# Loading the result rows of the last combination eight sequences ahead instead of two

### Which function is being tuned?

```
x = x + 0.5 * _L0_ffn_ref(_layernorm(x, axis=-1), ...)
x = x + _L0_attn_ref(_layernorm(x, axis=-1), ...)
x = x + 0.5 * _L0_ffn_ref(_layernorm(x, axis=-1), ...)
x = x + 0.5 * _L1_ffn_ref(_layernorm(x, axis=-1), ...)
x = x + _L1_attn_ref(_layernorm(x, axis=-1), ...)
x = x + 0.5 * _L1_ffn_ref(_layernorm(x, axis=-1), ...)
```

### What was edited?

The last combination gets a ring of its own, `Gl`, with eight slots for a sequence's rows (8192 float32 per partition), laid over the first part of the arena, and eight semaphores, one for each slot. SP issues the loads of sequences 0 to 7 at once, and after that the loads of s + 8 behind the store of s. A slot is reused once `s_cmb` of sequence s - 8 is raised. VectorE reads the rows from `Gl`. The other users of `fetch` and `G` keep two slots.

```diff
+LASTR = 8
+        Gl = view(0, LASTR * 2 * NT * D).rearrange("p (r k c d) -> p r k c d", r=LASTR, k=NT, c=2)
+        s_gla = [sem("last_rows_gathered%d" % k) for k in range(LASTR)]
+        def rows_of(f, s):
+            return Gl[:, s % LASTR] if f == 3 else G[:, s % 2]
+
         def rows_here(f, s):
+            if f == 3:
+                return s_gla[s % LASTR], 32 * (s // LASTR + 1)
             pair = f // 2 * SEQS // 2 + s // 2 + 1
             return (s_gat[s % 2], 32 * pair) if f % 2 else (s_gsl[s % 2], 16 * 2 * NT * pair)
...
-                if s >= 2:
-                    sp.wait_ge(s_cmb, nth(f, s - 2))
+                ring = LASTR if f == 3 else 2
+                if s >= ring:
+                    sp.wait_ge(s_cmb, nth(f, s - ring))
                 for c in range(2):
                     at = (c * SEQS + s) * T
-                    sp.dma_start(G[:, s % 2, :, c], Yt[at:at + T].rearrange("(k p) d -> p k d", p=P))\
-                      .then_inc(s_gat[s % 2], 16)
+                    sp.dma_start(rows_of(f, s)[:, :, c], Yt[at:at + T].rearrange("(k p) d -> p k d", p=P))\
+                      .then_inc(rows_here(f, s)[0], 16)
...
-            fetch(3, 0)
-            fetch(3, 1)
+            for s in range(LASTR):
+                fetch(3, s)
             for s in range(SEQS):
                 sp.wait_ge(s_cmb, nth(3, s))
                 sp.dma_start(ov[s], xr[:, s]).then_inc(s_out, 16)
-                if valid(s + 2):
-                    fetch(3, s + 2)
+                if valid(s + LASTR):
+                    fetch(3, s + LASTR)
...
-                        ins = vec.scalar_tensor_tensor(xr[:, s, k], G[:, s % 2, k, c], cw[:, s, c, k:k + 1], xr[:, s, k],
+                        ins = vec.scalar_tensor_tensor(xr[:, s, k], rows_of(f, s)[:, k, c], cw[:, s, c, k:k + 1], xr[:, s, k],
                                                        ALU.mult, ALU.add)
```

### What does the profiler show before the change?

How to read it: one execution, slowest core, us unless ns; L and a number is a source line. 1 busy time by engine, 2 the same in 40 slices (tenths; PEclk the granted TensorE clock), 3 DMA queues, 4 the chain that set the end, 5 groups by cost and what they waited for, 6 DMA issues and landing times.

```text
span 3206.8 us, 74414 instructions
## 1 busy us (share of the span) xinstructions
PE 2461.8 (77%) x24646; PEld 1580.8 (49%) x24646; DVE 2183.2 (68%) x6265; ACT 1621.6 (51%) x3370; POOL 1506.0 (47%) x1644
## 2 busy tenths in 40 slices
PE   2378859888989587723779579999999999958881
PEld 1266636666667466612668423333333333327770
DVE  3476757666666355566877578888888888836665
ACT  1245624444445255402457437666667667636660
POOL 4752054555443456556420364565566561135551
PEclk9989979899889689955889779999999999979995
DMA  7133222222222133232322111111111111012225
GB/s 162 55 93 105 87 83 65 68 68 70 58 63 62 36 104 107 72 93 83 91 86 83 51 57 47 37 45 51 38 45 51 38 41 42 13 44 73 71 73 167
DMA packets 250055, 222.86 MB, mean 69 GB/s; under 512 B 67078, under 2 KB 230668, under 8 KB 249164
## 3 DMA queue, kind: packets, MB, share of 16 engines
q1 hardware_dynamic: 216028, 148.82, 17.0%
q0 software_dynamic: 33664, 69.27, 7.1%
HBM read 114.00 MB, written 107.53 MB: 69 GB/s over the span
## 4 chain that ended last, share of the span: by engine, by line
PE 51%; DVE 14%; issue 12%; ACT 8%; another core or an unknown queue 6%; DMA 3%; SPq 3%; POOL 2%; ACTq 1%; DVEq 0%; POOLq 0%
PE PS L567 8%; PE PS L764 7%; PE PS L571 6%; PE PS L733 5%; PE PS L712 5%; PE PS L660 4%; ACT arena L913 3%; DVE mxs L1654 3%; ACT arena L970 2%; DVE xr L1346 2%; PE PS L716 2%; PE PS L782 2%; PE PS L720 2%; PE PS L741 2%
## 5 line engine op out<-in xcount | busy, mean ns | idle before, releaser
L1031 ACT ACTIVATE arena<-PS 128x512 f32<-128x512 f32 (+1 forms) x1344 | 702.8, 587 | 345.8 <-PE PS L733 175.5
L1174 POOL DMA_INDIRECT slot_inputs<-xs,slots x512 | 509.6, 995 | 545.8 <-PE PS L733 224.7
L1654 DVE TENSOR_REDUCE mxs<-PS 128x1 f16<-128x512 f32 x1024 | 651.4, 686 | 121.9 <-PE PS L712 111.9
L1248 POOL DMA_INDIRECT G<-block_outputs,places x256 | 252.9, 988 | 565.9 <-DMA block_outputs<-arena 292.4
L913 ACT ACTIVATE arena<-PS 128x256 f16<-128x256 f32 (+2 forms) x586 | 255.9, 442 | 375.2 <-remote 144.9
L712 PE MATMUL PS<-w,q 96*128 96x512 f16 x1024 | 402.2, 395 | 38.0 <-DVE mxs L1654 36.4
L1183 POOL DMA_INDIRECT choice_outputs<-arena x284 | 301.2, 1061 | 238.5 <-DVE arena L1567 88.1
L733 PE MATMUL PS<-q,w 100*128 100x512 f16 x1024 | 394.7, 388 | 18.4 <-ACT arena L1031 15.4
L1658 DVE TENSOR_REDUCE mxs<-PS 128x2 f16<-128x320 f32 x512 | 241.8, 492 | 211.4 <-PE PS L720 201.1
L571 PE MATMUL PS<-ident,arena 128*128 128x128 f32 x1084 | 212.8, 300 | 149.9 <-DMA arena<-slot_inputs 62.7
L1567 DVE TENSOR_TENSOR arena<-PS,arena 128x256 f16<-128x256 f32 x284 | 120.0, 422 | 281.2 <-ACT arena L913 258.1
(11 more groups left out here) (216 smaller groups left out, 4387.8 us busy)
## 6 DMA issues: line engine op xcount, KB each, us to landing
arena<-slot_inputs SPq DMA_DIRECT2D x284, 129.0 KB
block_outputs<-arena SPq DMA_DIRECT2D x142, 128.0 KB
qk_parts<-qk SPq DMA_DIRECT2D x64, 256.0 KB
G<-choice_outputs SPq DMA_DIRECT2D x64, 256.0 KB
q<-qk_parts SPq DMA_DIRECT2D x128, 96.0 KB
slot_inputs<-xs,slots POOLq DMA_INDIRECT x512
qk_parts<-qk SPq DMA_DIRECT2D x64, 128.0 KB
W<-qk_parts SPq DMA_DIRECT2D x128, 48.0 KB
```

The source lines that it names most:

```text
L1031: activate(pT[:, u % PTR, 0:n], PS[:, SC0 + u % NSC[a], 0:n], ACT.Exp, scale=SCALE).then_inc(s_pe, 1)
L1174: g.indirect_dma_start(Xs, bass.IndirectOffsetOnAxis(ap=slots[:, s, c, k:k + 1], axis=0), xs[:, n % XSR, c if f % 2 else 0, k], None).then ...
L1654: vec.tensor_reduce(mxs[:, m % 2, p % NT, QROWS + col:QROWS + col + 1], PS[:, MX0 + u % NMX], AX, ALU.max)\
```

### What were the times without the change?

| | |
|---|---|
| time, median of 3 runs | 2966.3 us (2964.46 to 2972.68) |
| span of the profiled execution | 3206.8 us |
| mean granted TensorE clock of it | 0.892 |
| busy share of the span | PE 77%, DVE 68%, ACT 51%, POOL 47% |
| DMA | 222.86 MB, mean 69 GB/s |
| last instruction of the last expert block on VectorE | 3141.2 us |
| last combination, first to last VectorE instruction | 3150.5 to 3204.0 us |

### What was predicted before the run?

The prediction took the round trip through a two-slot ring as the last stage's bound. With 48 transfers at 0.904 us from 3148.2 plus 0.9, the end moves from 3206.8 to 3192.5: 2966.3 - 14.3 = 2952.0 us, range 2946 to 2963.

### Did it help?

The edit saved 0.59% of the run time.

The changed kernel takes 2950.1 us (median of 5 runs, 2949.3 to 2955.9) against 2966.8 us for the kernel before beside it (5 runs): the difference of the medians is 16.7 us (a quotient of 0.9944). The ratio on record is 0.9941 with a 95% interval of 0.9929 to 0.9953, so by the interval 14 to 21 us less. The forecast was 2952.0 us and 14.3 us less, range 2946 to 2963.

The account below looks back on a forecast made before the run.

Parts of the forecast that it names:

- The bound: Last stage: the round trip through a ring of two, 6.86 us per round, bounds it, not VectorE or DMA engines.
- The removed waits: Last stage: thirteen VectorE waits for rows, 16.5 us, go as far as nothing else takes their place.
- What takes its place: Last stage: a full DMA queue, 48 transfers at 0.904 us, 43.4 us against 37.1 us of VectorE.
- The four stores that were to be still under way then: Sign in the last stage: some four stores are still under way when VectorE ends.
- well off 290: Sign for the last stage's DMA queue: the forecast is wrong if the rate is well off 290 GB/s.
- VectorE becomes the bound: Rival, last stage: queue over 320 GB/s leaves only the last store after VectorE; 16.4 us less, 2949.9 us; chance 0.12.
- VectorE's own time: Last stage: the same 128 combining instructions, 2.32 us per sequence, 37.1 us in all, unchanged.
- The start: Last stage: first loads issue at 3147.02 as before, first combination stays at 3150.45; change 0.
- SP: Last stage: SP is held at the pace of service beyond some five transfers; nobody waits for a store but the end.
- The last store under load: End of the kernel: high HBM latency could land the last store 1.8 us later, gain 12.5 us; left out of the forecast.
- From the profile to the timed runs: Last stage's 14.3 us carried unscaled from the profile to the median, 2952.0 us; scaled it would be 13.2 us, 2953.1.
- the case that was given 0.62: Main forecast for the last stage: the DMA queue is late next, 12 to 15.5 us less; chance 0.62.

Follow-up runs that it names:

- the second execution: The changed kernel profiled and timed once more, without a further edit: 2949.9 us, ratio 0.9943, last stage 42.6 us.
- The kernel before, again: The kernel before without any edit, run once more for a second profile: 2967.0 us against 2969.5 beside it, ratio 0.9995, last stage 59.2 us.
- the half with eight slots: Changed kernel, last stage combining only the first 256 tokens of each sequence, all transfers kept: 2954.8 us, ratio 0.9953, stage 41.2 us.
- the one with the stores last: Changed kernel with half of the last combination left out and all 16 stores issued behind all 32 loads: 2954.0 us, ratio 0.9955, stage 43.4 us.

### Why was the prediction right, and where its steps were off?

**The bound.** Right: the round trip through two slots. With the depth alone put back, the whole gain goes (two slots in the arena); with four or eight slots, and the order and the queue of the stores varied, it stays.

**The removed waits.** I put 16.5 us of VectorE's idle time at stake. All but 0.2 us of it went.

**What takes its place.** Here the sum was off, by one term: the time of a transfer in the full queue. I served all 48 transfers at 290 GB/s, 43.4 us, and so had the queue as the next bound, with the last bytes 4.0 us after VectorE's last instruction and the end 0.9 us behind them. It is 290 only for the 16 loads in front; the other 32 transfers go at 345, 0.76 us each, so that the queue needs 14.5 + 24.3 = 38.8 us. VectorE ends at about the same time and the last store finds the queue all but empty (83 GB/s in the microsecond from 2945), 2.7 us from VectorE's end to the end. The four stores that were to be still under way then are not there, and the rate of 343 is what the prediction itself had named as a sign of being wrong, "well off 290". That is the rival that I gave 0.12 (VectorE becomes the bound), with 16.4 us less; the stage lost 17.4 from one profile to the other (59.8 to 42.35). The flat 290 in the rows was a row of loads only. I had used the bursts with stores among the loads, 287 GB/s, as support for it, but their mean held gaps and ramps; the microsecond from 3158 within them has 343. (The 327 of the earlier trace rows stands before the first store is issued and belongs to a start of the queue.) The highest steady rate in any last stage was 346. It isn't the most that the DMA engines do in this kernel: early in the profile after, where SP loads weights in two transfers of 1024 KB beside some scatters by GpSimd, stands

```profile
56.00:63.00 7.00, 0.00 (x0) 0.00 (x0) 0.00 (x0) 0.00 (x0) 2.73 (x3) 1.00 1.06 373
```

The Trainium skill (DMA: Bandwidth & Descriptors, Bandwidth) has 425 GB/s for a load of 16 MB issued from GpSimd; neither of these stretches reaches it, and no transfer in them has that size.

**VectorE's own time.** 37.1 us in the sum, 35.95 measured. The eight instructions of a sequence take 2.31 us after a wait and 2.23 when the sequence before runs into them. So sixteen times a row that follows a wait was 1.2 us too long.

**The start.** I had 3.43 us from the first issue to the first combination; it was 3.67, and 3.80 in the second execution. The kernel before, again, took 3.55. It isn't the eight-deep queue that delays the first rows: two slots in the arena took 3.81, three 4.19 and four 3.59, in no order with the depth.

**SP.** Right in kind: it is held at the pace of service, 12.65 us for the first 16 issues against 12.32 for fourteen loads of x, and the first store goes out at 2917.84, 12.7 us after the first load; the sum had 11.2 (3158.2). Nobody waits for it.

**The last store under load.** By the figures of the Trainium skill (DMA: Bandwidth & Descriptors, Latency and other measured facts) the prediction estimated up to 1.8 us more. The 2.7 us from VectorE's end to the end of the stage are the 2.8 of the kernel before. The last store isn't a case of high load here, since the queue had drained by then. In the half with eight slots and in the one with the stores last the queue is full almost to the end. There the bytes stop between 2953.5 and 2954 (end 2954.7) and between 2946.5 and 2947 (end 2947.6), so the end comes 0.6 to 1.2 us behind them, with 0.9 in the kernel before: 1.8 us more don't show.

**From the profile to the timed runs.** The stage's 17.4 us (16.6 between the two second executions) against 16.7 timed: microseconds carried over unscaled, as forecast.

So the forecast held, 14.3 us against 16.7, but not the case that was given 0.62, a queue that ends last with 12 to 15.5 us less. That the time came out near is in part luck. The queue's time was put 4.6 us too high (43.4 against 38.8), and the end moved by only some 2 us for it, because VectorE's own time stands right before the queue's and takes over as the bound. That VectorE's sequences were shorter than in the sum is the other 1.2 us, the same way.

### What carries over to other kernels?

When an engine waits for a transfer through a ring of buffers, compare the round trip (its own work, the issue, the landing) with slots times its work for one: that says how many slots are needed, with one to spare since the landing gets longer as more is in flight (3.4 us with two slots, 4.4 with four). Here four did nearly what eight do. Then add up the transfers at the rate of a full queue, for it stands next in line; and take that rate from a stretch with the same mix of loads and stores.

### What did the runs show of the hardware that was not expected?

A full queue of 256 KB transfers with rows of 512 bytes is served at 290 GB/s (DMA share 1.20) if it holds loads alone, for 20 us without a change, once the first 8 us or so after its first issue are over. With a store for every two loads it is 343 to 346 GB/s (share 1.15), and stores alone have 344 to 346 as well. Worked out from these rates, three transfers mixed take 2.28 us, two loads alone 1.81, and a store added to them only 0.47, where it takes 0.76 by itself. No run shows what holds the loads back.
